# First-group loads of the 8-wide heads: head row outermost, key bands in three parts during the projections

### What does this kernel compute?

```python
x = x + _L0_xattn_ref(_layernorm(x, axis=-1), ctx_768, ...)   # x: 1 x 1024 x 128, context: 1 x 6404 x 96
q = (query @ Wq + bq).reshape(B, Nq, H, D).transpose(0, 2, 1, 3)         # H = 16, D = 8
k = (key_value @ Wk + bk).reshape(B, Nkv, H, D).transpose(0, 2, 1, 3)
v = (key_value @ Wv + bv).reshape(B, Nkv, H, D).transpose(0, 2, 1, 3)
attn = jnp.einsum('bhqd,bhkd->bhqk', q, k) * scale
attn = jax.nn.softmax(attn, axis=-1)
x = jnp.einsum('bhqk,bhkd->bqhd', attn, v).reshape(B, Nq, Cq)
return x @ Wo + bo
```

### What does the change do?

The source patterns of the band loads have a head's 8 rows as outermost dimension, with the two copies (of the keys) or the two parts (of the queries) inside; the outermost dimension was the one of size 2. The partitions of a band take another order thereby, the same for keys and queries. The keys of a layer's first group come in three parts, of chunks 0 to 4, 5 to 9 and 10 to 12. The first part is issued between the chunk stores 6 to 9, the second behind the stores 11 and 12, the last once all chunks are stored. The first half's queries are issued ahead of the last part, the second half's behind it. GpSimd waits for the larger count of landings. In layer 2 the loop over the groups starts at the second.

```diff
--- before.py
+++ after.py
@@ -65,6 +65,8 @@
 NKV = 3
 KVST = [len(range(k, NC, NKV)) for k in range(NKV)]
 NLOAD = 3
+KPARTS = ((0, 5), (5, 10), (10, NC))
+KWHEN = {6: ((0, 0),), 7: ((0, 1),), 8: ((0, 2),), 9: ((0, 3),), 11: ((1, 0), (1, 1)), 12: ((1, 2), (1, 3))}
 EARLY = 10
 LOADS = [len(range(k, NC, NLOAD)) for k in range(NLOAD)]
 assert NVG == NC and ST % RING == 0
@@ -1188,7 +1190,8 @@
                         def loads():
 
                             pool.wait_ge(s["v_copied"], CHUNKED[layer] + NVG)
-                            pool.wait_ge(s[f"k_in{par}"], gi * (16 * 2 * G) + 16 * 2 * G * (NG // 2 * n + 1))
+                            parts = 0 if par else (len(KPARTS) - 1) * (n + 1)
+                            pool.wait_ge(s[f"k_in{par}"], gi * (16 * 2 * G) + 16 * 2 * G * (NG // 2 * n + 1 + parts))
 
                         for half in range(2):
                             with pool.If(mode >= 1):
@@ -1988,19 +1991,35 @@
                     if c == (10 if n else 6):
                         sp.wait_ge(s["q_split"], QSPLIT[layer] + 3)
                         sp.dma_start(qscr[n].rearrange("l p n -> p l n"), qs[:, :, :]).then_inc(s["q_scr"], 16)
-                sp.wait_ge(s["k_scr0"], 16 * ((NC + 1) // 2) * (n + 1))
-                sp.wait_ge(s["k_scr1"], 16 * (NC // 2) * (n + 1))
+                    for part, j in KWHEN[c] if c in KWHEN else ():
+                        if j == 0:
+                            stored(n, KPARTS[part][1])
+                        for l in range(2):
+                            keys_in8(n, 0, j, l, part)
+                sp.wait_ge(s["q_scr"], 16 * (n + 1))
+                queries_in8(n, 0, 0)
+                stored(n, NC)
+                for j in range(G):
+                    for l in range(2):
+                        keys_in8(n, 0, j, l, len(KPARTS) - 1)
+                queries_in8(n, 0, 1)
                 if n == 0:
                     with_stores8()
                 else:
                     without_stores8()
 
-            def keys_in8(n, g, j, l):
+            def stored(n, chunks):
+
+                sp.wait_ge(s["k_scr0"], 16 * ((NC + 1) // 2 * n + (chunks + 1) // 2))
+                sp.wait_ge(s["k_scr1"], 16 * (NC // 2 * n + chunks // 2))
+
+            def keys_in8(n, g, j, l, part=None):
 
                 h8 = slice((g * G + j) * HD8, (g * G + j + 1) * HD8)
                 at = 32 * j + 2 * HD8 * l
-                sp.dma_start(kb[at:at + 2 * HD8, g % 2, :].bitcast(F32),
-                             kscr[n, l, h8, :].unsqueeze(0).to_broadcast([2, HD8, SP])).then_inc(s[f"k_in{g % 2}"], 16)
+                k0, k1 = (0, SP) if part is None else (KPARTS[part][0] * HT, min(SP, KPARTS[part][1] * HT))
+                sp.dma_start(kb[at:at + 2 * HD8, g % 2, k0:k1].bitcast(F32),
+                             kscr[n, l, h8, k0:k1].unsqueeze(1).to_broadcast([HD8, 2, k1 - k0])).then_inc(s[f"k_in{g % 2}"], 16)
 
             def queries_in8(n, g, half):
                 for j in range(G):
@@ -2008,7 +2027,8 @@
                     for c in range(2):
                         at = 32 * j + 2 * HD8 * c
                         sp.dma_start(qh[at:at + 2 * HD8, half, :].bitcast(F32),
-                                     qscr[n, :, h8, half * HT:(half + 1) * HT]).then_inc(s[f"q_in{half}"], 16)
+                                     qscr[n].rearrange("l p n -> p l n")[h8, :, half * HT:(half + 1) * HT])\
+                            .then_inc(s[f"q_in{half}"], 16)
 
             def weights1(p):
 
@@ -2018,12 +2038,6 @@
 
             def with_stores8():
 
-                for j in range(G):
-                    for l in range(2):
-                        keys_in8(0, 0, j, l)
-                sp.wait_ge(s["q_scr"], 16)
-                for half in range(2):
-                    queries_in8(0, 0, half)
                 sp.wait_ge(s["zeros_set"], 9)
                 weights1(0)
                 sp.wait_ge(s["in_wkv"], 32)
@@ -2055,17 +2069,14 @@
             def without_stores8():
 
                 n, layer = 1, 2
-                for g in range(NG):
+                for g in range(1, NG):
                     if g >= 2:
                         sp.wait_ge(s["av_done"], TILES[layer] + RING + ST * 2 * (g - 1))
                     for j in range(G):
                         for l in range(2):
                             keys_in8(n, g, j, l)
-                    if g == 0:
-                        sp.wait_ge(s["q_scr"], 16 * (n + 1))
                     for half in range(2):
-                        if g:
-                            sp.wait_ge(s["av_done"], TILES[layer] + RING + ST * (2 * (g - 1) + half + 1))
+                        sp.wait_ge(s["av_done"], TILES[layer] + RING + ST * (2 * (g - 1) + half + 1))
                         queries_in8(n, g, half)
 
             def keys_values1(p, c):
```

### What does the profiler show before the change?

One profiled execution on the slowest core, in us unless ns is written; L12 is line 12 of the kernel. 1 busy time (PEld: TensorE's weight loads), 2 busy tenths in 40 slices (PEclk: granted clock), 3 DMA queues, 4 the chain that ended last, 5 costly groups with the idle time before them and its releaser, 6 DMA issues.

```text
span 4192.8 us, 77517 instructions
## 1 busy us (share of the span) xinstructions
PE 3710.2 (88%) x26700; PEld 1367.4 (33%) x26704; DVE 1719.9 (41%) x1661; ACT 2600.1 (62%) x2756; POOL 462.6 (11%) x1843
## 2 busy tenths in 40 slices
PE   4699989899989999999999999827888888798989
PEld 3232333333443333333333333311111111355444
DVE  4122212212337777777777777720000000343344
ACT  3688888888335565555555555419999999401321
POOL 0122212121000000000000000002222222200210
PEclk7899999999989999999999999969999999898999
DMA  3122212121211111111111110020000000010000
GB/s 129 75 82 76 84 64 86 66 83 65 65 53 32 40 41 35 41 40 35 41 40 36 40 40 1 16 92 37 7 32 13 24 3 0 34 30 1 0 10 28
DMA packets 107860, 179.98 MB, mean 43 GB/s; under 512 B 22260, under 2 KB 45456, under 8 KB 106224
## 3 DMA queue, kind: packets, MB, share of 16 engines
q1 hardware_dynamic: 107632, 176.64, 12.2%
HBM read 107.13 MB, written 69.47 MB: 42 GB/s over the span
## 4 chain that ended last, share of the span: by engine, by line
PE 67%; ACT 14%; issue 9%; DVE 4%; SPq 2%; DMA 1%; ACTq 1%; DVEq 0%; POOLq 0%; POOL 0%
PE ps L619 17%; PE ps L644 17%; ACT probs L961 14%; PE ps L455 6%; PE ps L443 5%; PE ps L529 3%; PE ps L423 2%; PE ps L420 2%; PE ps L508 2%; PE ps L777 2%; SPq L2010 2%; PE ps L788 2%; PE ps L836 2%; DMA qz<-q_scratch 1%; PE ps L850 1%
## 5 line engine op out<-in xcount | busy, mean ns | idle before, releaser
L961 ACT ACTIVATE probs<-ps 128x1024 f32<-128x1024 f32 x1632 | 1522.4, 1084 | 307.5 <-PE ps L443 307.0
L1055 ACT ACTIVATE probs<-ps 128x1024 f32<-128x1024 f32 x816 | 836.1, 1025 | 593.7 <-PE ps L619 579.6
L1679 DVE TENSOR_TENSOR vbuf<-vbuf,probs 128x1024 f32<-128x1024 f32 (+1 forms) x800 | 972.3, 1223 | 333.4 <-ACT probs L1055 333.4
L455 PE MATMUL ps<-probs,vst 128*32 128x512 f32 x6528 | 884.2, 614 | 141.7 <-ACT probs L961 141.0
L443 PE MATMUL ps<-qz,kst 32*128 32x512 f32 x3264 | 419.5, 502 | 196.3 <-DMA qz<-q_scratch 135.4
L443 PEld LDWEIGHTS ps<-qz,kst 32*128 32x128 f32 x3264 | 163.7, 184 | 891.2 <-issue 347.3
L1507 DVE COPY qs<-ps 128x512 f32<-128x512 f32 (+1 forms) x208 | 141.6, 681 | 723.9 <-PE ps L420 384.0
L1203 POOL CAST kst<-kb 128x128 fp32r x816 | 239.3, 293 | 1544.4 <-PE ps L455 1318.4
L619 PE MATMUL ps<-probs,kb 64*64 64x512 f32 x2560 | 332.1, 589 | 0.0
L1545 DVE COPY work<-ps 128x512 f32 x16 | 11.1, 692 | 762.3 <-PE ps L455 762.3
L619 PE MATMUL ps<-probs,qz 64*64 64x512 f32 x2048 | 267.7, 594 | 6.8 <-issue 6.5
(11 more groups left out here) (364 smaller groups left out, 3056.2 us busy)
## 6 DMA issues: line engine op xcount, KB each, us to landing
kv_scratch<-qs SPq DMA_DIRECT2D x192, 256.0 KB, 2.0
kb<-k_scratch SPq DMA_DIRECT2D x64, 408.0 KB
kb<-kv_scratch SPq DMA_DIRECT2D x72, 256.0 KB, 2.9
qz<-kv_scratch SPq DMA_DIRECT2D x64, 256.0 KB, 2.9
k_scratch<-klo SPq DMA_DIRECT2D x24, 512.0 KB, 2.7
vbuf<-in_L_ffn_W SPq DMA_DIRECT2D x32, 256.0 KB, 3.1
klo<-kv_scratch SPq DMA_DIRECT2D x32, 256.0 KB, 2.9
qs<-kv_scratch SPq DMA_DIRECT2D x24, 256.0 KB, 3.0
```

The lines of the kernel that those rows point to most:

```text
L455: mm = pe.matmul(ps[32 * j:32 * j + 32, 6 + half, :], vst[:, r, 32 * j:32 * j + 32], probs[:, r, j * HT:(j + 1) * HT], start=start, stop=stop)
L961: act.activation(probs[:, r, b * T:(b + 1) * T].rearrange("p (h n) -> p h n", h=2), ps[:, 2 * buf:2 * buf + 2, :], ACT.Exp, scale=HD8 ** - ...
L1055: act.activation(pr1[:, (u + 2 * odd) % 4], ps[:, 2 * b:2 * b + 2, :], ACT.Exp, scale=HD64 ** -0.5)\
L1679: dve.tensor_tensor(sum1[0:k, odd, h], sum1[0:k, odd, h], e, ALU.add).then_inc(s["added"], 1)
```

### How fast was the old version?

| What | Value |
|---|---|
| median of 3 runs | 4194.42 us (4188.96 to 4196.33) |
| the profiled execution | 4194.53 us, its span 4192.8 us |
| TensorE busy | 3710.2 us, 88% of the span |
| ScalarE busy | 2600.1 us, 62% |
| VectorE busy | 1719.9 us, 41% |
| GpSimd busy | 462.6 us, 11% |
| `kb` from `k_scratch` | 64 issues of 408 KB |
| `qz` from `q_scratch` (the tensor that holds `qh`) | 128 issues of 32 KB |
| `k_scratch` from `klo` | 24 issues of 512 KB, 2.7 us from issue to landing |

### What happened to the run time?

Change in run time: -2.4%.

The changed kernel takes 4091.8 us (median of four runs; 4089.7 to 4092.6) against 4191.7 us before, measured beside it: a ratio of 0.976, 95% interval 0.9743 to 0.9777. The forecast was 4082 us, 4066 to 4102. The profiled execution has a span of 4088.0 us, against 4192.8 us before.

The account below looks back on a forecast made before the run. The first group's transfers were taken to bound the start of attention in layers 0 and 2. Savings of 57 and 58 us, together 115, less 3 for queued stores, gave 4082 us, between 4066 and 4102.

Parts of the forecast that it names:

- the waits lie wholly on the path that sets the end: TensorE's idle time before the first score matmul, 65.86 us in layer 0 and 69.55 in layer 2, all delays the end.
- the number of engines follows the outermost dimension: First group's band loads, layers 0 and 2: the source pattern's outermost size 2 explains why only two of 16 engines work.
- eight engines move the bands about four times as fast: Band loads with 8 outermost should move about four times as fast as the old 52 to 55 GB/s.
- the path from the last chunk store to the first score is 16 us: Layers 0 and 2, after the change: 20 issues in 12.8 us, 2.7 us to land, 0.5 us of staging and matmuls.
- 3 us off, over both layers, for stores that queue behind band loads: An estimated 3 us taken off the 115 us gain, for chunk stores queuing behind early band loads.

### Why was the prediction right on the outcome and where its steps failed?

The kernel became 100 us faster (4191.7 to 4091.8 us), where 112 us was forecast, and the time lies in the stated range. The main cause is that at the start of the attention of layers 0 and 2 the load of the first group's keys and queries holds up the engines for a much shorter time: TensorE's wait for it fell from 65.86 to 11.45 us in layer 0 and from 69.55 to 15.23 us in layer 2, and behind these starts the program kept its length within 2 us. From the first chunk store to the first score matmul it is 64.1 us instead of 110.5 in layer 0 and 74.0 instead of 129.2 in layer 2: 46.4 + 55.2 = 101.6 us.

**What did it.** The larger part is the order of the dimensions in the band loads. With it alone the kernel took 4124.1 us, 70 us less than before; with the three parts alone 4174.6 us, 19 us less; with both 100 us less. In the stretches from the first chunk store to the first score the order alone saves 73 us, the parts alone 19 us and both 102 us, more than the sum of the two. Each helps the other. With the old order the early parts run on two engines and the chunk stores issued behind them land late (up to 15.9 us from issue to landing), so that the last chunk store of layer 0 goes out 60.2 us after the first instead of 37.9; with the new order alone 3.34 MB still come behind the last store.

**Step: the waits lie wholly on the path that sets the end.** Held: their shrinking by 101.6 us is, within 3.2 us, the whole difference of the spans, 104.8 us.

**Step: the number of engines follows the outermost dimension.** Held. With 2 outermost the loads keep 0.12 to 0.13 of the 16 engines busy, with 8 outermost 0.48 to 0.54, with 16 or 32 rows outermost 0.9 to 1.0. The Trainium skill's page "DMA: Bandwidth & Descriptors", section "Why a DMA increments its semaphore by 16 and not by 1", states the rule for the number of engines: the largest number up to 16 that divides the slowest dimension of both patterns. The trace agrees, with shares of 0.13 for two engines of 16 and 0.48 to 0.54 for eight.

**Step: eight engines move the bands about four times as fast.** Failed for loads of whole bands (408 KB into 16 neighbouring partitions): they moved 104 to 122 GB/s against 52 to 55, twice as fast. Neither the number of engines nor the twofold reading of each row is the limit: in a variant in which two later groups load other rows, and so compute something else, loads of 16 different rows into 16 partitions kept all 16 engines busy and moved 106 to 116 GB/s. Loads of 32 rows into 32 partitions moved 201 to 212. These rows were also half as long, 13 KB, but the changed kernel's early key parts, with rows of 10 KB into 16 partitions, moved only 128 GB/s; so for rows of this length the number of partitions is the limit. Still shorter loads escape it: the last ones of layer 2's first group, of 88 and 32 KB into 16 partitions each, moved 197 GB/s on eight engines (2724 to 2728 us), nearly the four times of the forecast. Why these do better stays open. The Trainium skill's page "SBUF — State Buffer", section "Door 1: The DMA port swizzle", says that the rate depends on how many of 16 ports the partitions reach, four neighbouring partitions sharing one; an estimate from its 435 GB/s for all 16 is 109 GB/s for four ports and 218 for eight. The rates of the whole bands (104 to 122 GB/s) and of the 32 partitions (201 to 212) lie near these. The 197 GB/s of the short loads lies far above the 109, and there the measurement decides; whether loads into different partitions overlapped no view shows.

That the time was met in spite of this miss is no merit of the step: the forecast's sum priced the loads left for the end by their issues and one landing time and did not use the rate. The rate could enter only through the two mis-sized terms below, as 0.72 MB of keys (three of 13 chunks) are left for the end. With the bulk left for the end (2.82 MB, early parts of one chunk each) the kernel took 4122.5 us.

**Step: the path from the last chunk store to the first score is 16 us.** The forecast took 20 issues, 2.7 us until the last load lands, as for a chunk store, and 0.5 us of staging. Somewhat short: 18.2 us in layer 0 and 18.9 us in layer 2. The 20 issues took 13.8 us instead of 12.8, since an issue with the new patterns takes 0.645 us where 0.583 was the old one's; the last load then took another 3.8 to 4.4 us until staging began, not 2.7; staging took the 0.5 to 0.6 us. In layer 2 the DMA share is 0.50 from 2720 to 2722 us and 0.52 from 2724 to 2728, which is eight engines of 16 busy almost without a gap, so the transfers may set this path there as much as the issues; no run separates the two.

**Step: 3 us off, over both layers, for stores that queue behind band loads.** Mis-sized; the 3 us rested on no row. Layer 0's projections took 8.0 us longer, layer 2's 0. In layer 0 the chunk stores' longest time from issue to landing rose from 5.2 to 8.1 us. ScalarE, which must wait until one of the two buffers of key chunks has been stored, stood still for 5.48 us once and began again at 52.47 us. The profile names no releaser for it, but the store of that buffer, issued at 45.01 us, landed 7.4 us later, at 52.4 us. With early parts of a fifth of the bytes, and as many issues, the stretch from the first chunk store to the last fell from 45.9 to 39.4 us, near the 37.9 before: the bytes did most of it. Layer 2 was spared: its projections are slower in any case, 55.1 us from the first chunk store to the last. Its stores landed within 4.7 us, but for the last two, whose buffers no later chunk of the layer needs, and ScalarE's waits before its copies were those of the kernel before (the longest 2.04 and 2.05 us), ended by TensorE's projection and not by a buffer. With the parts and the old order its waits for a buffer appear there too, up to 6.47 us, and its stretch grows to 68.5 us.

The two mis-sized terms make up the difference: 8.0 us in place of 3, and 18.2 and 18.9 us in place of 16 twice, are 10.1 us of the 12 by which the gain was overrated.

### What carries over to other kernels?

When all engines wait for transfers, read the DMA share before the rate: a share that stays at n/16 hints at n engines in use (0.12 to 0.13 for two, 0.48 to 0.54 for eight), and a small outermost dimension is the first suspect. More engines do not help without end: 16 at a share near 1 moved no more into 16 partitions than eight did (106 to 116 against 104 to 122 GB/s). In such a case write more partitions with one load; 32 gave 201 to 212. Loads issued early in parts, on top of the new order, saved another 28 us in the stretches from the first chunk store to the first score, and they cost 8.0 us of projections in layer 0, where the stores behind them held a buffer that was needed again.

### What did the runs show of the hardware?

A DMA engine can count as busy in the share without moving its full rate: 16 engines at a share of 0.9 to 1.0 moved only 106 to 116 GB/s into 16 partitions with rows of 25.5 KB, as much as eight at 0.5. Shorter loads went faster: eight engines at shares of 0.48 to 0.54 moved 104 to 122 GB/s with rows of 25.5 KB, 128 with rows of 10 KB and 197 with rows of 5.5 KB and less, always into 16 partitions a load. The time of an issue depends on the pattern: SyncE took 0.645 us for a band load with 8 rows outermost and two inside, 0.583 us with two outermost and 8 inside, and 0.42 us for the load of 16 or 32 plain rows of the same size.
